# Shared feed-forward halves between the steps after attention, expert results scattered to their tokens, and layer norms on POOL

### Which function is being tuned?

```python
x = x + self_attention(layernorm(x))          # 16 heads of 16
x = x + cross_attention(layernorm(x), ctx)    # 64 context rows per batch
h = layernorm(x)
probs = softmax(h @ w_router.T)               # 8 experts
weight, expert = top_k(probs, 2); weight /= weight.sum()
moe    = sum over the 2 chosen experts e of weight * (relu(h @ w1[e].T)**2 @ w2[e].T)   # F = 256
shared = relu(h @ ws1.T)**2 @ ws2.T           # FS = 512
x = x + shared + moe
```

### What does the change do?

Six of the sixteen shared halves (n = 0 to 5) are placed between the steps of the chain after attention, on all engines; their x halves are loaded there, and the shared weights are split in the last attention batch. The square of four of these six is on POOL. The other ten halves stay behind the tiles. Each scattered row now gets a pair (result row number, weight) scattered to meta_rows; a tile loads its pairs, ACT scales the result by the weight, and POOL scatters it to the token's place in y_rows. The results are later loaded with plain DMAs, added pairwise by POOL and to x by DVE. The expert weights are loaded into the buffer of their low part. The norms move from ACT (with DVE's offset) to one POOL operation per tile.

```diff
@@ tensor: after attention @@
+            pe.wait_ge(ws_lo, 2)
             values(B - 1, 1, SLOTS - 1)
+            shared_up(0, 0)
             in_end = turn_sums(B - 1, NG - 1, in_end)
+            shared_up(0, 1)
             in_end = turn_heads(B - 1, 0, in_end)
             in_mid = turn_heads(B - 1, 1, in_mid)
+            shared_up(1, 0)
             in_end = project_out(B - 1, 0, in_end)
             in_mid = project_out(B - 1, 1, in_mid)
+            shared_up(1, 1)
             for k in range(KD):
                 in_mid = front_transposes(B - 2, 1, k, in_mid)
             in_mid = router(B - 2, in_mid)
+            shared_down(0, [0])
...
             in_mid = context_logits(B - 1, in_mid)
             in_end = count_rows(B - 2, in_end)
+            shared_up(2, 0)
+            shared_up(2, 1)
             in_mid = turn_probs(B - 1, in_mid)
+            shared_down(1, [0])
             in_mid = context_values(B - 1, 0, in_mid)
             in_end = context_values(B - 1, 1, in_end)
+            shared_down(1, [1])
+            shared_up(3, 0)
+            shared_up(3, 1)
+            shared_down(2)
             in_mid = front_transposes(B - 1, 1, 0, in_mid)
             in_end = front_transposes(B - 1, 1, 1, in_end)
+            shared_up(4, 0)
             in_mid = router(B - 1, in_mid)
+            shared_down(3)
             in_end = count_rows(B - 1, in_end)
+            shared_up(4, 1)
+            shared_up(5, 0)
+            shared_up(5, 1)
+            shared_down(4)
+            shared_down(5)
@@ gpsimd: norms, squares, scatters @@
+            def row_norm(a, r):
+                n = 2 * a + r
+                pool.wait_ge(f_rstd, n + 1)
+                if n > 0:
+                    pool.wait_ge(f_tr, KD * n)
...
+                for t in range(TB):
+                    pool.tensor_scalar(normed(a, r)[:, t, :], tile(a, t)[:, 0], mv[1][:, t, 0:1],
+                                       rstd[1][:, t:t + 1], ALU.subtract, ALU.mult
+                                       ).then_inc(f_norm, 1)
+            def scatter_meta(a, tiles=range(TB)):
+                for t in tiles:
+                    for i in range(2):
+                        pool.indirect_dma_start(
+                            meta_rows, bass.IndirectOffsetOnAxis(ap=rows_i[:, i, t:t + 1], axis=0),
+                            meta[:, a * TB + t, i, :], None).then_inc(meta_out, 16)
+            def shared_square(n):
...
+                for q in range(2):
+                    pool.wait_ge(relus_done, 2 * n + q + 1)
+                    pool.tensor_tensor(sq_s[:, q, :], relu_s[:, q, :], relu_s[:, q, :], ALU.mult
+                                       ).then_inc(sqs_done, 1)
...
+            shared_square(0)
             row_inverse_std(B - 2, 1)
+            row_norm(B - 2, 1)
             row_inverse_std(B - 1, 0)
+            row_norm(B - 1, 0)
+            shared_square(1)
+            scatter_rows(B - 2)
             row_inverse_std(B - 1, 1)
-            scatter_rows(B - 2)
+            row_norm(B - 1, 1)
+            shared_square(2)
+            shared_square(3)
+            scatter_meta(B - 2)
             scatter_rows(B - 1)
-            for u in range(RING):
-                pool.wait_ge(yt_out[u], 16 * (TILES // RING))
-            for b in range(2):
-                fetch_results(b, b)
...
+            scatter_meta(B - 1)
+            for t in range(TILES):
+                pool.wait_ge(yt_done, t + 1)
+                pool.indirect_dma_start(
+                    y_rows, bass.IndirectOffsetOnAxis(ap=mt[:, t % META, 0:1].bitcast(I32), axis=0),
+                    yt[:, t % RING, :], None).then_inc(yt_out[t % RING], 16)
+            for n in range(HALVES):
+                b, h = divmod(n, 2)
+                if h == 0:
+                    pool.wait_ge(got_in[b], 32)
+                pool.tensor_tensor(got[:, b, 0, 2 * h:2 * h + 2, :],
+                                   got[:, b, 0, 2 * h:2 * h + 2, :],
+                                   got[:, b, 1, 2 * h:2 * h + 2, :], ALU.add
+                                   ).then_inc(add1_done, 1)
@@ scalar: tile result @@
-                act.activation(yt[:, u % RING, :], bank[6 + u % 2][:, 0:D], ACT.Copy
-                               ).then_inc(yt_done, 1)
+                act.activation(yt[:, u % RING, :], bank[6 + u % 2][:, 0:D], ACT.Copy,
+                               scale=mt[:, t % META, 1:2]).then_inc(yt_done, 1)
@@ sync: loads of the tiles, loads of the results @@
+            for n in range(RING):
+                tile_load(n, rows[n])
+            sp.wait_ge(meta_out, 16 * 2 * TB * B)
+            for n in range(RING):
+                meta_load(n, rows[n])
+            for n in range(RING, TILES):
+                row = tile_row(n)
+                tile_load(n, row)
+                meta_load(n, row)
...
+                for i in range(2):
+                    first_row = i * B * S + b * S
+                    sp.dma_start(got[:, b, i],
+                                 y_rows[first_row:first_row + S].rearrange("(t p) d -> p t d", p=P)
+                                 ).then_inc(got_in[b], 16)
@@ tensor: behind the tiles @@
+            for n in range(2 * EARLY, HALVES):
+                shared_down(n)
+                if n + 2 < HALVES:
+                    for q in range(2):
+                        shared_up(n + 2, q)
```

More of the change, by code:

```diff
@@ L52 @@
 RING = 4
-LAG = 2
-ROUTE_STEPS = 18
+META = 2 * RING
+EARLY = 3
+HALVES = 2 * B
+SPARE = E * ROOM
+RESULTS = 2 * B * S
+ROUTE_STEPS = 16
 HB = S // 2
@@ L170, in decoder_layer @@
         hs = [sb(f"hs{i}", [P, 2, NFS, HB], F32R) for i in range(2)]
+        with ExitStack() as results:
+            got = results.enter_context(nc.sbuf_tensor("got", [P, B, 2, TB, D], F32))
         w1 = [sb(f"w1_{i}", [P, E, KD, F], F32R) for i in range(2)]
@@ L176, in decoder_layer @@
         wsraw = sb("wsraw", [P, 2, 2 * FS])
[L177 to L187, removed]
+        xs3 = sb("xs3", [P, 2, KD, HB])
+        xs2 = [sb(f"xs2_{i}", [P, 2, KD, HB], F32R) for i in range(2)]
+        relu_s = sb("relu_s", [P, 2, 2 * HB])
+        sq_s = sb("sq_s", [P, 2, 2 * HB])
         xt = sb("xt", [P, RING, D])
@@ L194, in decoder_layer @@
         hT2 = [sb(f"hT2_{i}", [P, 2, F // P, P], F32R) for i in range(2)]
[L195 to L198, removed]
+        fin_a = sb("fin_a", [P, B * TB, E])
+        fin_b = sb("fin_b", [P, E, E])
+        fin_c = sb("fin_c", [1, E])
+        tab_a = sb("tab_a", [1, TILES, E])
+        tab_b = sb("tab_b", [1, TILES, E])
+        tab_c = sb("tab_c", [1, 2, TILES])
+        tab_t = sb("tab_t", [1, TILES])
+        tab_0 = sb("tab_0", [1, TILES])
+        mt = sb("mt", [P, META, 2])
         x_in = [sem(f"x_in{i}") for i in range(B)]
@@ L445, in _ @@
                 sp.wait_ge(scr_out[i], 32 * B)
+            half_load(0)
+            half_load(1)
+            context_load(B - 1)
+            sp.wait_ge(s_ready, 64 * B)
+            sp.dma_start(w1[1][:].bitcast(F32), w1_t).then_inc(w1_in, 16)
+            sp.wait_ge(pv_done, SLOTS * B)
+            sp.dma_start(w2[1][:].bitcast(F32), w2_t).then_inc(w2_in, 16)
+            half_load(2)
+            half_load(3)
+            sp.wait_ge(zeros_set, 1)
+            sp.dma_start(x_rows[SPARE:].rearrange("(e p) d -> p e d", p=P),
+                         zeros[:].unsqueeze(1).to_broadcast([P, E, D])).then_inc(zero_out, 16)
+            sp.dma_start(meta_rows[SPARE:].rearrange("(e p) c -> p e c", p=P),
+                         pads[:, E:2 * E, :]).then_inc(zero_out, 16)
+            turned_store(B - 2)
+            half_load(4)
+            half_load(5)
+            turned_store(B - 1)
+            sp.wait_ge(pj_done, 2 * B)
             sp.dma_start(tab_0[:], table_d).then_inc(table_in, 16)
-            turned_store(B - 2)
-            context_load(B - 1)
-            turned_store(B - 1)
             sp.wait_ge(zero_done, 1)
@@ L489, in _ @@
             sp.wait_ge(rows_out, 16 * 2 * TB * B)
[L490 to L517, removed]
@@ L518, in _ @@
-            for b in range(B - 2, B):
-                block_out(b)
-            sp.wait_ge(out_done, 16 * B)
+            for n in range(RING):
[7 more added lines that the diff above has]
+                meta_load(n, row)
+                if n in (META, META + 1):
+                    half_load(2 * EARLY + n - META)
+                if n in (2 * META, 2 * META + 1):
+                    half_load(2 * EARLY + 2 + n - 2 * META)
@@ new lines, in _ @@
+            for u in range(RING):
+                sp.wait_ge(yt_out[u], 16 * (TILES // RING))
+            sp.wait_ge(l2_done, TILES)
+            for b in range(3):
+                results_load(b)
+            half_load(10)
+            for b in range(3, 5):
+                results_load(b)
+            half_load(11)
+            for b in range(5, B):
+                results_load(b)
+            half_load(12)
+            half_out(0)
+            half_out(1)
+            half_load(13)
```

(281 more changed lines are left out.)

422 lines of the change are left out of this document (137 added, 285 removed).

### Where does the old version spend its time?

One profiled execution on the slowest core, in us unless ns is written; L12 is line 12 of the kernel. 1 busy time (PEld: TensorE's weight loads), 2 busy tenths in 40 slices (PEclk: granted clock), 3 DMA queues, 4 the chain that ended last, 5 costly groups with the idle time before them and its releaser, 6 DMA issues. The chain is left out here.

```text
span 968.1 us, 17903 instructions
## 1 busy us (share of the span) xinstructions
PE 857.0 (89%) x5232; PEld 512.7 (53%) x5232; DVE 682.6 (71%) x1664; ACT 597.5 (62%) x1355; POOL 249.6 (26%) x245
## 2 busy tenths in 40 slices
PE   4599999999989999999999999986239999989996
PEld 2223335335435444444543533445239999989996
DVE  3678687788777878878878788724646656646776
ACT  3237676676666667576567567665226666668773
POOL 1104211311250260242143030030430000025775
PEclk9679999999999999999999999996559999999999
DMA  3725931224143234134225425010244444434654
GB/s 109 172 49 125 197 102 52 66 67 94 45 131 75 52 118 85 37 102 113 52 78 142 94 73 205 4 45 27 88 130 127 138 132 141 134 120 133 180 181 142
DMA packets 91717, 100.64 MB, mean 104 GB/s; under 512 B 14822, under 2 KB 85606, under 8 KB 91366
## 3 DMA queue, kind: packets, MB, share of 16 engines
q1 hardware_dynamic: 85478, 82.70, 30.9%
q0 software_dynamic: 6144, 16.79, 5.6%
HBM read 59.26 MB, written 39.85 MB: 102 GB/s over the span
## 5 line engine op out<-in xcount | busy, mean ns | idle before, releaser
L1324 DVE TENSOR_REDUCE mneg<-bank 128x1 f32<-128x512 f32 x512 | 335.8, 683 | 110.4 <-PE bank L570 108.5
L1053 ACT ACTIVATE probs<-bank 128x512 f32<-128x512 f32 x512 | 284.3, 602 | 197.2 <-PE bank L625 195.6
L570 PE MATMUL bank<-KS,QS 96*128 96x512 bf16 x512 | 201.9, 396 | 26.1 <-DVE mneg L1324 15.5
L625 PE MATMUL bank<-QS,KS 98*128 98x512 bf16 x512 | 195.1, 384 | 1.9 <-ACT probs L1053 1.5
L638 PE MATMUL bank<-probs,VO 128*32 128x512 f32 x1024 | 136.4, 604 | 6.7 <-ACT o_sb L999 6.1
L625 PEld LDWEIGHTS bank<-QS,KS 98*128 98x128 bf16 x512 | 50.4, 99 | 137.1 <-ACT probs L1053 74.5
L1973 POOL DMA_INDIRECT got<-y_rows,result_now x64 | 71.0, 1109 | 178.7 <-DMA y_rows<-yt 153.1
L570 PEld LDWEIGHTS bank<-KS,QS 96*128 96x128 bf16 x512 | 50.1, 98 | 116.4 <-DVE mneg L1324 79.8
L1918 POOL DMA_INDIRECT x_rows<-xn,rows_i x64 | 66.6, 1041 | 35.7 <-DVE rows_i L1536 19.1
L825 PE MATMUL bank<-w,xT 128*128 x432 | 71.8, 302 | 0.2 <-DVE xT L1723 0.2
L825 PE MATMUL bank<-w,hT 128*128 x432 | 69.3, 295 | 0.1
(11 more groups left out here) (139 smaller groups left out, 1253.2 us busy)
## 6 DMA issues: line engine op xcount, KB each, us to landing
qk_parts<-parts SPq DMA_DIRECT2D x32, 384.0 KB, 2.5
QS<-qk_parts SPq DMA_DIRECT2D x192, 64.0 KB, 3.1
KS<-qk_parts SPq DMA_DIRECT2D x192, 64.0 KB, 3.2
xt<-x_rows SPq DMA_DIRECT2D x72, 128.0 KB, 2.0
y_rows<-yt SPq DMA_DIRECT2D x72, 128.0 KB, 1.9
xs<-in_x SPq DMA_DIRECT2D x8, 512.0 KB, 6.3
x_turned<-xrT SPq DMA_DIRECT2D x8, 512.0 KB, 3.1
xs<-x_turned SPq DMA_DIRECT2D x16, 256.0 KB, 5.1
```

Source lines behind the costliest of these rows:

```text
L570: pe.matmul(bank[4 + n % 2][:], QS[par][0:KS_ROWS, m, q * P:(q + 1) * P], KS[par][0:KS_ROWS, m, :], start=True, stop=True).then_inc(mx_rea ...
L625: pe.matmul(bank[n % NSB][:], KS[par][0:KM_ROWS, h, kb * P:(kb + 1) * P], QS[par][0:KM_ROWS, h, :], start=True, stop=True).then_inc(s_read ...
L1053: act.activation(probs[:, s % 2, j, :], bank[(GH * s + j) % NSB][:], ACT.Exp, scale=HD ** -0.5).then_inc(exp_done, 1)
L1324: dve.tensor_reduce(mneg[:, g % 2, m % GH * TB + q:m % GH * TB + q + 1], bank[4 + n % 2][:], AX.X, ALU.max, negate=True).then_inc(max_done, 1)
```

### How fast was the old version?

| what | value |
|---|---|
| time, median of 3 (lowest to highest) | 971.09 us (969.57 to 971.31) |
| profiled execution: time, span | 969.9 us, 968.1 us |
| PE / PEld busy | 857.0 us (89%) / 512.7 us (53%) |
| DVE / ACT / POOL busy | 682.6 / 597.5 / 249.6 us |
| mean granted TensorE clock | 0.951 |
| HBM read / written | 59.26 / 39.85 MB |

### Faster or slower?

New time over old: 1.0177, so slower.

The changed kernel takes 987.83 us (median of 4, 986.5 to 990.32), the kernel before 971.2 us: a ratio of 1.0177, 95% interval 1.0152 to 1.0202. It is slower; the forecast was 948 us.

The account below looks back on a forecast made before the run. The prediction took POOL as the tighter engine in the chain, with TensorE full in the tiles and nearly full in the shared halves. Terms: 971 - 34 - 3 + 16 + 2 - 3 = 949 us; predicted 948 us, range 930 to 965 us.

Parts of the forecast that it names:

- the norms' move to POOL in attention: In attention, ScalarE loses its norms and mostly idle POOL gains them; TensorE's waits for maxima and ScalarE's copies give 3 us back.
- The twelve norm operations of the chain: In the chain after attention, twelve norm operations at about 0.73 us each add 9 us to POOL.
- 16 us more were forecast: The chain after attention takes in six shared halves and grows to an estimated 82 us, 16 us longer.
- The rival by which TensorE stays at half clock there: In the chain, 34 us become 68, the chain grows to about 110 us, kernel near 977 us; chance of slower 0.08.
- the fit of the halves into TensorE's idle time: In the chain, the halves' 34 us at full clock fit TensorE's idle 41 us, but not without waits.
- POOL's sum: In the chain, POOL's 22.7 us grow by scatters 20, squares 9 and norms 9 us to 61 us in 66.
- not 37: At the kernel's end, six halves leaving save 34 us, and plain loads instead of indirect fetches save 3 us more.
- 2 us forecast for their start: At the start of the expert tiles, 2 us are lost where the first tiles wait for their result numbers.

### Why was the prediction wrong?

**The step that failed is the norms' move to POOL in attention.** The prediction called POOL mostly idle there, put no cost on the norms' own time and booked a gain of 3 us; attention ended 25.6 us later (673.5 us of the span, before 648.0). With all norms put back on ACT, and all else changed, the kernel took 962.2 us instead of 987.8, and attention ended at 649.5 us. The norms alone, moved to POOL in the kernel before, made 998.7 us of 971. So the norms on POOL are the main cause of the slower time, worth 25.6 us in the changed kernel; without them the change is a gain of 0.9%.

**What the prediction missed was the order on TensorE, not POOL's load.** POOL was busy 292 of the 650 us from 20 to 670 us, and with the norms on ACT its 64 scatters of result numbers stayed and cost attention next to nothing (649.5 us, before 648.0). But a norm of four tiles took 4.9 us there (1233 ns a tile) and 2.4 us on ACT (590 ns), and TensorE, which runs in order, has the transposes of these tiles at a fixed place between the scores. It came there 1.7 to 3.4 us too early in seven places of attention, 14.5 us in all. Another 3.3 us (before, 0.2) came once, at a row of maxima that is late in every kernel whose first norm is on POOL (2.6 to 3.3 us). After four of the seven waits the granted clock was 0.56 to 0.64 over the next 3.5 us, between the levels of 1.2 and 2.4 GHz; what full speed would have saved of these 3.5 us, 3.5 x (1 - clock), is by estimate 1.3 to 1.6 us each and 5.8 us in all. These add up to 23.4 of the 25.6 us, beyond what the kernel before has. Counted as a whole, against the changed kernel with its norms on ACT, TensorE was idle 13.7 us longer from 20 us to the end of attention and busy 10.4 us longer with practically the same matmuls (3162 and 3159), at a mean clock of 0.96 for 0.98. With only the two later norms of a batch back on ACT, whose transposes are the ones that wait, attention ended at 651.8 us.

**The price was taken from the wrong row.** The twelve norm operations of the chain were priced at 0.73 us, the row of an addition of two 128x256 tiles, and those of attention not at all; the operation with two scalars per partition took 1.23 us. The Trainium skill, "GPSIMD Engine Reference", section "3.1 Elementwise — side-by-side cycle accounting", gives about 2.6 cycles an element for two inputs and, at best, 1.8 for a tight loop, at 1.2 GHz. For 512 elements of two inputs that makes 1.11 us, an estimate, and the trace is near it (1.16 us); for 256 it makes 0.55 us, and the trace has 0.73. For a norm of 256 elements, one input, the lower figure would make 0.38 us, and here the measurement, 1.23 us, decides.

**The chain was undersized: 16 us more were forecast, 23.1 came (24.7 with the norms on ACT).** The rival by which TensorE stays at half clock there did not come true: the chain's clock rose from 0.60 to 0.82. What failed is the fit of the halves into TensorE's idle time, with POOL as the engine that sets the pace. POOL's sum was near (61 us forecast, 64.4 measured), but moving the norms off it, 13 us, made the chain no shorter, and TensorE's waits were filled less than assumed. With the norms on ACT its busy time in the chain grew by 34.7 us (25.5 to 60.2), and its idle time fell only from 42.5 to 32.5 us. Taking the 16 scatters of result numbers of the last two batches out of the chain as well shortened it by 4.8 us and the kernel by 2.7 us. By the trace, the largest waits left are those for the steps of a half on the other engines between its two matmuls (13.6 us in two waits without those scatters); that was read, not tried. The forecast had no term for these steps.

**The end of the kernel gained 31.5 us, not 37.** The six halves left as forecast, but three of the x halves of the last stage stood in the queue behind two or three batches of results. With the norms on ACT and, beside that, these halves ahead of a batch's results, that stage took 66.9 us instead of 74.2, 39.3 less than before, and the kernel 957.4 us instead of 962.2. So the forecast size was there to be had, once the loads stand in the right order.

**What held:** the tiles kept their pace (147.3 us, before 146.0), with 2 us forecast for their start and 1.4 measured. With 25.6 us in attention in place of the -3, the forecast's other terms make 971 - 34 - 3 + 16 + 2 + 25.6 = 978 us, and the chain (7.1 us more than forecast) and the end (5.5 us less gained) account for the rest, to within 3 us. The way to be slower that the prediction named, half clock in the chain and 977 us, is on the right side by luck: its reason did not occur.

### What carries over to other kernels?

An engine that is mostly idle is not free for work in somebody's in-order path: compare the time from release to result on the old engine and the new one, and look at where the consumer's program has the instruction that needs it. Price an operation by a row of the same kind, not only of the same shape. When loads of different urgency share a queue, put what the bottleneck engine needs next ahead of bulk.

### What did the runs show of the hardware?

- POOL's `tensor_scalar` with two per-partition scalars took 1233 ns for 128x256 float32, `tensor_tensor` 729 ns for the same shape, ACT's scale and bias 590 ns.
- After TensorE's wait of 1.74 to 1.77 us for a normed tile the granted clock of the next 3.5 us was 0.59 and 0.64 in two batches and 1.00 in three others. What decides between them was not tried.
- POOL's addition of two 128x512 tiles in the last stage took 1595 ns, its square of the same size in the chain 1165 ns. What slows it was not tried.
